# Ten groups of gathered tiles fetched row by row by SyncE instead of by GpSimd's indirect DMA

### What does this kernel compute?

```python
# layer 2, second application (gather_nodes "l2f")
h = jnp.einsum('ni,rio->rno', x, W)
msg = h[etype, src]                                 # one row of 128 per edge
sums = jax.ops.segment_sum(msg, dst * 8 + etype, num_segments=N * 8)
mean = sums / jnp.maximum(cnt, 1.0)[:, None]
...
# layers 1 and 3 (attention_edges "l1te" and "l3te")
alpha = jnp.einsum('ehd,ehd->eh', q[dst], k[src])   # k and v rows of one edge: 256 numbers
ex = jnp.exp(alpha - segment_max(alpha, dst)[dst])
agg = segment_sum(v[src] * (ex / segment_sum(ex, dst)[dst]), dst)
```

### Which lines change?

GpSimd skips four groups of four tiles in `l2f` and three in each walk. SyncE fetches those instead: for each of the 128 partitions it loads four row numbers into registers and issues four DMAs of one row each (512 bytes in `l2f`, 1,024 in the walks) into buffers of their own. In `l2f` the first 128 partitions come before the first window's stores, and nine more with each window; in a walk nine come with each batch, in 14 and a bit of every 18 batches. GpSimd's ring is counted over the groups that it still fetches. In `l3te` the unused `mf` and half of `weights` are dropped.

```diff
+def indices_of(nc, index, p, first, count, top):
+    _, values = nc.values_load_multi_w_load_instructions(
+        index[p:p + 1, first:first + count], engines=(mybir.EngineType.SP,), min_val=0, max_val=top,
...
+    return values
...
 # gather_nodes
+        singly = st.sb("singly", [P, 2, G, D])
+        alone = [S // G * k for k in (12, 22, 36, 50)]
+        pooled = [n for n in range(T // G) if n not in alone]
...
             @block.gpsimd
             def _(pool):
-                for t in range(MOST):
-                    n = t // G
-                    if t >= R and t % G == 0:
-                        pool.wait_ge(summed, t - R + G)
-                    pool.indirect_dma_start(rows[:, t % R, :], None, table, bass.IndirectOffsetOnAxis(index[:, t:t + 1], 0)) \
-                        .then_inc(gathered[n % (R // G)], 16)
+                for m, n in enumerate(pooled):
+                    if m >= R // G and n * G < MOST:
+                        pool.wait_ge(summed, G * (pooled[m - R // G] + 1))
+                    for t in range(n * G, min(n * G + G, MOST)):
+                        pool.indirect_dma_start(row_of(n, t % G), None, table,
+                                                bass.IndirectOffsetOnAxis(index[:, t:t + 1], 0)) \
+                            .then_inc(gathered[m % (R // G)], 16)
...
             @block.sync
             def _(sp):
+                def fetch_rows(first, last):
+                    for one in range(first, min(last, len(alone) * P)):
+                        j, p = one // P, one % P
+                        if p == 0 and j >= 2:
+                            sp.wait_ge(summed, G * (alone[j - 2] + 1))
+                        own_rows = indices_of(nc, index, p, alone[j] * G, G, table.shape[0] - 1)
+                        for i in range(G):
+                            sp.dma_start(singly[p:p + 1, j % 2, i, :], table[bass.ds(own_rows[i], 1), :]) \
+                                .then_inc(single_in[j % 2], 16)
+
                 nodes.load(sp)
+                fetch_rows(0, P)
                 for k in range(NW):
+                    fetch_rows(P + 9 * k, P + 9 * k + 9)
                     nodes.keep_h(sp, k)
                     nodes.keep_x(sp, k)
                     if k >= 1:
...
 # attention_edges
+        singly = st.sb("singly", [P, G, 2 * D])
+        alone = [GS * (18 * j + 15) + 1 for j in range(3)]
...
             @block.sync
             def _(sp):
+                def fetch_rows(first, last):
+                    for one in range(first, min(last, len(alone) * P)):
+                        j, p = one // P, one % P
+                        if p == 0 and j >= 1:
+                            sp.wait_ge(weighted, alone[j - 1] + 1)
+                        own_rows = indices_of(nc, g.src_i, p, alone[j] * G, G, NP - 1)
+                        for i in range(G):
+                            sp.dma_start(singly[p:p + 1, i, :], g.pair_d[bass.ds(own_rows[i], 1), :]) \
+                                .then_inc(single_in, 16)
+
...
                     sp.dma_start(ends[:, b, :, :], view(g.ends_d.tensor, s * S, [[0, HS], [TA, 2], [1, S]])) \
                         .then_inc(mask_in[b], 16)
+                    fetch_rows(s // 18 * P + min(P, 9 * (s % 18)), s // 18 * P + min(P, 9 * (s % 18) + 9))
                     if late and s >= LAG + 2:
                         o.store(sp, s - LAG - 2)
                         o.fetch(sp, s - LAG)
```

More of the change, by code:

```diff
@@ L86, in tiles_before @@
     return MOST if k == NW - 1 else k * (MOST - 1) // (NW - 2)
+def indices_of(nc, index, p, first, count, top):
+    _, values = nc.values_load_multi_w_load_instructions(
+        index[p:p + 1, first:first + count], engines=(mybir.EngineType.SP,), min_val=0, max_val=top,
+        skip_runtime_bounds_check_because="the tables hold row numbers of the table that they index")
+    return values
 def view(tensor, offset, pattern):
@@ L805, in gather_nodes, with row_of @@
         rows = st.sb("rows", [P, R, D])
+        singly = st.sb("singly", [P, 2, G, D])
         sel = st.sb("sel", [P, V, G, P])
+        alone = [S // G * k for k in (12, 22, 36, 50)]
+        pooled = [n for n in range(T // G) if n not in alone]
+        single_in = [sem(f"{name}_single{b}") for b in range(2)]
+        def row_of(n, i):
+            if n in alone:
+                return singly[:, alone.index(n) % 2, i, :]
+            return rows[:, pooled.index(n) % (R // G) * G + i, :]
         ps = [st.ps(f"ps{b}") for b in range(B)]
@@ L848, in _ @@
                         pe.wait_ge(sel_made, n + 1)
-                        if t < MOST:
-                            pe.wait_ge(gathered[n % (R // G)], 16 * (G * (n // (R // G)) + min(G, MOST - t)))
+                        if n in alone:
+                            pe.wait_ge(single_in[alone.index(n) % 2], 16 * G * P * (alone.index(n) // 2 + 1))
+                        elif t < MOST:
+                            m = pooled.index(n)
+                            pe.wait_ge(gathered[m % (R // G)], 16 * (G * (m // (R // G)) + min(G, MOST - t)))
                     if t % 2 == 0 and t >= B:
                         pe.wait_ge(added, t - B + 2)
-                    nc.tensor.matmul(ps[t % B][:, 0:D], sel[:, n % V, t % G, :], rows[:, t % R, :],
+                    nc.tensor.matmul(ps[t % B][:, 0:D], sel[:, n % V, t % G, :], row_of(n, t % G),
                                      start=True, stop=True).then_inc(summed, 1)
@@ L1501, in attention_edges, with rows_of @@
         rows = g.xh[:, 0:R * 2 * D].rearrange("p (r f) -> p r f", f=2 * D)
+        singly = st.sb("singly", [P, G, 2 * D])
+        alone = [GS * (18 * j + 15) + 1 for j in range(3)]
+        pooled = [n for n in range(T // G) if n not in alone]
+        single_in = sem(name + "_single")
+        def rows_of(n):
+            if n in alone:
+                return singly[:, :, :]
+            r = pooled.index(n) % RG * G
+            return rows[:, r:r + G, :]
         local = st.sb("local", [P, 2, S * P], BF16)
@@ L1520, in attention_edges @@
         ex = st.sb("ex", [P, P])
-        mf = st.sb("mf", [P, P])
-        weights = st.sb("weights", [P, 2, 2, S, HS])
+        mf = st.sb("mf", [P, P]) if first else None
+        weights = st.sb("weights", [P, 2, 2 if first else 1, S, HS])
         fall = st.sb("fall", [HS, 1])
@@ L1549, in _ @@
             def _(pool):
[L1550 to L1555, removed]
+                for m, n in enumerate(pooled):
+                    if m >= RG and n * G < MOST:
+                        pool.wait_ge(weighted, pooled[m - RG] + 1)
+                    for t in range(n * G, min(n * G + G, MOST)):
+                        pool.indirect_dma_start(rows_of(n)[:, t % G, :], None, g.pair_d,
+                                                bass.IndirectOffsetOnAxis(g.src_i[:, t:t + 1], 0)) \
+                            .then_inc(gathered[m % RG], 16)
             @block.sync
             def _(sp):
+                def fetch_rows(first, last):
[7 more added lines that the diff above has]
+                                .then_inc(single_in, 16)
                 if late:
@@ L1795, in product @@
                 def product(n):
-                    r = n % RG * G
-                    dve.wait_ge(gathered[n % RG], 16 * (G * (n // RG) + min(G, MOST - n * G)))
+                    if n in alone:
+                        dve.wait_ge(single_in, 16 * G * P * (alone.index(n) + 1))
+                    else:
+                        m = pooled.index(n)
+                        dve.wait_ge(gathered[m % RG], 16 * (G * (m // RG) + min(G, MOST - n * G)))
                     dve.wait_ge(looked, n + 1)
@@ L1801, in product @@
                     nc.vector.tensor_tensor(prod[:, n % 2, :, :], pq[n % 2][:, :].rearrange("p (s f) -> p s f", f=D),
-                                            rows[:, r:r + G, D:], ALU.mult).then_inc(used, 1)
+                                            rows_of(n)[:, :, D:], ALU.mult).then_inc(used, 1)
                 def reduce(n):
@@ L1907, in weigh @@
                 def weigh(n):
-                    k, r = n % GS * G, n % RG * G
+                    k = n % GS * G
                     dve.wait_ge(taken, n // GS + 1)
@@ L1912, in weigh @@
                     nc.vector.tensor_tensor(ve[:, n % V, :, 0:D].rearrange("p s (h d) -> p s h d", h=heads),
-                                            rows[:, r:r + G, 0:D].rearrange("p s (h d) -> p s h d", h=heads),
+                                            rows_of(n)[:, :, 0:D].rearrange("p s (h d) -> p s h d", h=heads),
                                             px[n // GS % 2][:, 0, k:k + G, 0:heads].unsqueeze(3).broadcast_to([P, G, heads, HD]),
```

### What did one profiled run look like?

The page is one execution under the profiler, slowest core; times in us unless marked ns, Lnnn a source line. Parts: engine busy times, 40 slices in busy tenths (PEclk is TensorE's granted clock), DMA queues, the critical chain, the costliest instruction groups (busy, mean ns, idle before and its releaser), DMA issues. The chain is left out here.

```text
span 6145.6 us, 90163 instructions
## 1 busy us (share of the span) xinstructions
PE 4273.8 (70%) x19028; PEld 3419.1 (56%) x19028; DVE 4081.2 (66%) x11899; ACT 1216.3 (20%) x3505; POOL 4082.1 (66%) x4195
## 2 busy tenths in 40 slices
PE   4687878757777777797877878444444457777776
PEld 3576767646666666444555555333333346666665
DVE  8455555548888887745666666344444448888886
ACT  5122222221111111351111111011111112222221
POOL 2477777757777774105777777577777757777772
PEclk9987777767776665998889898655555557777776
DMA  2444444434444444265455554322222254444443
GB/s 57 125 112 116 115 116 115 116 93 138 133 138 133 137 134 87 66 258 200 152 160 158 154 159 148 65 66 65 66 66 65 66 109 136 141 145 141 142 145 64
DMA packets 451977, 737.64 MB, mean 120 GB/s; under 512 B 103370, under 2 KB 309283, under 8 KB 444996
## 3 DMA queue, kind: packets, MB, share of 16 engines
q0 software_dynamic: 173296, 436.67, 27.4%
q1 hardware_dynamic: 269684, 289.63, 14.5%
q10 hardware_dynamic: 8592, 6.82, 0.5%
HBM read 613.74 MB, written 120.20 MB: 119 GB/s over the span
## 5 line engine op out<-in xcount | busy, mean ns | idle before, releaser
L1554 POOL DMA_INDIRECT xh<-pair_d,src_i x1658 | 1637.5, 988 | 583.4 <-issue 502.1
L2380 POOL DMA_INDIRECT l2e_rows<-msg_d,msg_i x829 | 798.0, 963 | 444.5 <-issue 229.4
L964 POOL DMA_INDIRECT l0e_rows<-node_d,src_i x832 | 790.2, 950 | 308.0 <-issue 226.5
L819 POOL DMA_INDIRECT l2f_rows<-msg_d,msg_i x829 | 785.8, 948 | 290.8 <-issue 241.1
L1119 PE MATMUL l0e_ps<-l0e_rows,l0e_sel 128*128 128x256 f32 x1664 | 754.1, 550 | 245.7 <-DVE early_acc L1184 180.7
L853 PE MATMUL l2f_ps<-l2f_rows,l2f_sel 128*128 128x128 f32 x1664 | 429.0, 424 | 580.4 <-DVE l2f_sel L872 340.8
L853 PEld LDWEIGHTS l2f_ps<-l2f_rows,l2f_sel 128*128 128x128 f32 x1664 | 374.2, 317 | 662.8 <-DVE l2f_sel L872 375.4
L2493 PE MATMUL l2e_ps<-l2e_rows,l2e_sel 128*128 128x256 f32 x1664 | 538.5, 450 | 184.1 <-DMA l2e_rows<-msg_d,msg_i 141.5
L1184 DVE TENSOR_TENSOR early_acc<-early_acc,l0e_ps 128x264 f32 x832 | 356.6, 429 | 436.5 <-PE l0e_ps L1120 222.9
L884 DVE TENSOR_TENSOR xh<-xh,l2f_ps 128x128 f32 x832 | 238.8, 287 | 516.7 <-PE l2f_ps L853 409.3
L2552 DVE TENSOR_TENSOR l_acc<-l_acc,l2e_ps 128x256 f32 x832 | 348.8, 419 | 302.6 <-PE l2e_ps L2493 299.5
(11 more groups left out here) (435 smaller groups left out, 7786.8 us busy)
## 6 DMA issues: line engine op xcount, KB each, us to landing
l0e_rows<-in_edge_attr_dram SPq DMA_DIRECT2D x832, 64.0 KB, 1.9
msg_d<-l2a_msg SPq DMA_DIRECT2D x50, 1024.0 KB
l1te_local<-local_d SPq DMA_DIRECT2D x52, 512.0 KB
l2e_local<-local_d SPq DMA_DIRECT2D x52, 512.0 KB
l3te_local<-local_d SPq DMA_DIRECT2D x52, 512.0 KB
xh<-pair_d,src_i POOLq DMA_INDIRECT x1658, 2.9
msg_d<-l2e_msg SPq DMA_DIRECT2D x50, 512.0 KB, 3.2
l0e_rows<-node_d,src_i POOLq DMA_INDIRECT x832, 2.7
```

The lines of the kernel that those rows point to most:

```text
L819: pool.indirect_dma_start(rows[:, t % R, :], None, table, bass.IndirectOffsetOnAxis(index[:, t:t + 1], 0)) \
L964: pool.indirect_dma_start(rows[:, t % R, 0:D], None, table, bass.IndirectOffsetOnAxis(g.src_i[:, t:t + 1], 0)).then_inc(gathered[t % R], 16)
L1554: pool.indirect_dma_start(rows[:, t % R, :], None, g.pair_d, bass.IndirectOffsetOnAxis(g.src_i[:, t:t + 1], 0)).then_inc(gathered[n % RG], 16)
L2380: pool.indirect_dma_start(rows[:, t % R, :], None, table, bass.IndirectOffsetOnAxis(index[:, t:t + 1], 0)).then_inc(gathered[t % R], 16)
```

### How long did it take before?

| what | value |
|---|---|
| time, median of 3 | 6148.11 us |
| the profiled execution: its own time, its span | 6147.64 us, 6145.6 us |
| mean granted TensorE clock | 0.737 of full speed |
| busy PE, DVE, ACT, POOL | 4273.8, 4081.2, 1216.3, 4082.1 us |
| GpSimd's gathers in the walks (L1554) | 1336.2 to 2420 us and 4980 to 6050 us, 1658 tiles, median 946 ns each and 0.30 us of issue between two |
| GpSimd's gathers in `l2f` (L819) | 3902.5 to 4939.7 us, 829 tiles |
| one batch: first walk, third layer's walk, one window in `l2f` | 20.4, 20.9, 20.0 us |
| SyncE's waits for `fall` in the walks (L1572, L1573) | 990.1 and 888.9 us |
| SyncE's waits in `l2f` (L719, L714) | 741.9 and 198.0 us |

### What happened to the run time?

The kernel now needs 27.4% more time.

The change makes the kernel slower: 7836.86 us (median of 9 runs) against 6148.07 us (median of 10 runs of the kernel before beside them), a ratio of 1.2743 with a 95% interval of 1.2729 to 1.2757. The forecast was 7880 us, in a range of 7350 to 8350 us. The profiled execution took 7842.78 us, its span is 7840.7 us. Before, its span was 6145.6 us.

A forecast was written before the change was run, and what follows sets the result against it. The prediction took SyncE's queue to pace the changed kernel, GpSimd having paced these stages before. 6148 + 750 (first walk) + 820 (layer 3's walk) + 250 (layer 2's second pass) - 40 = 7928 us, lowered to 7880; range 7350 to 8350 us.

The forecast's parts named there:

- GpSimd paces these stages: Touched stages: GpSimd paces them with 0.95 us gather and 0.30 us issue per tile; skipping 40 tiles saves at most 50 us.
- a row costs 2.2 us on SyncE: SyncE's queue: one register load and four DMAs, 0.83 + 3 x 0.52 = 2.4 us, perhaps 2.0, taken as 2.2.
- a discount for small transfers: SyncE's row price: 2.4 us by its parts, perhaps 2.0 for such small transfers, so 2.2 was taken.
- the rows stand in a loop with the local table: Walks: nine rows delay the table's load; batches take 38 us instead of 20.4 and 40 instead of 20.9, +750 and +820 us.
- the arrival of the table: Walks: the local table's load needs about 6 us to arrive, leaving only some 2 us free.
- a return of 40: Walks: the batches without rows give back perhaps 40 us.
- layer 2's second pass loses 250 us: Layer 2's second pass: some 190 + 100 us added, of which 40 return at the end, +250 us.
- the rows ahead of the first store: Layer 2's second pass: the first 128 rows end near 4185 us, where the first store left at 3998; some 190 us.
- the pace: Layer 2's second pass: each window costs SyncE 20 + 2.4 us instead of GpSimd's 20.0, 43 times; some 100 us.
- The strongest way to the other side: SyncE idles some 19 us a batch; were row DMAs almost free to issue, 6098 us; chance of faster 0.02.
- The sum: Whole kernel: 6148 + 750 + 820 + 250 - 40 = 7928 us.
- A further 48 us: Whole kernel: 7928 us lowered to 7880 us, since a row may be somewhat cheaper than 2.2 us.

### Why was the prediction right in its mechanism, and where its sizes were off?

**The main cause.** The kernel became 1689 us slower because the row fetches stand in SyncE's one queue between things that other engines wait for. In a walk, nine rows (36 DMAs and nine register loads, 21 us) are written between a batch's masks and the next batch's table of local destinations. VectorE needs that table before it can compute the value (`fall`) which releases SyncE's next masks, so the 21 us became part of a circle: 36.25 us a batch in the first walk instead of 20.4, 39.1 instead of 20.9 in layer 3's. With the same rows fetched at another point of the queue, just behind the load of the table, the batch took 22.03 us and the kernel 6710.1 us instead of 7836.9. That one move returns some 1130 of the 1689 us, with no DMA taken away. It shows that the order did it, not the load that 5,120 small DMAs put on the transfers. Most of what stays is SyncE's own time for the rows: layer 2's second pass still lost 327 us, and the walks 85 and 159 us, as their batches now take what the queue needs, 22.0 and some 24.6 us. The register loads are half of that price: with row addresses fixed and no loads, every DMA in its place, nine rows took 10.7 us instead of 21.0 and a batch of the first walk 26.7 us instead of 36.25.

**The claim that GpSimd paces these stages, and that the 40 gathers are worth at most 50 us.** It held in size. With each group fetched by a single DMA of fixed rows, GpSimd still relieved, the kernel took 6099.0 us against 6140.4, 41 us less by the medians and 47 by the ratio (30 to 64 by the interval). Layer 2's second pass gave 23 us for 16 tiles. The walks gave 6 and 10 us, where 12 tiles at 1.25 us are 15, and walks that were not touched moved by up to 7 us; that GpSimd alone paces the walks is not shown.

**The claim that a row costs 2.2 us on SyncE** (a row being one load of four row numbers and four DMAs). Measured: 2.29 us (548 DMAs, 137 rows, in 314.23 us). The parts were other than was taken. DMAs of one row follow each other every 0.44 us instead of 0.52 (four in 1.56 us, the last of them 0.23 long, so 1.33 / 3). But the load of four registers takes 567 ns in the median, where the one-register load of the kernel before took 278, and the first DMA comes some 0.96 us after the fourth of the row before (2.29 less 3 x 0.44) instead of 0.83. The two errors went against each other: the parts had made 2.4 us, and 2.2 was a discount for small transfers. The Trainium skill, "DMA: Bandwidth & Descriptors", section "Latency and other measured facts", gives a floor of about 600 ns for such a register load; the 567 ns lie just under it, the 278 ns of the kernel before far below it, and the measurement decides.

**The claim that the rows stand in a loop with the local table, 38 us a batch in the first walk and 40 in layer 3's.** The loop is as forecast. The term that was mis-sized is the arrival of the table. It was put at 6 us, from the very first load of layer 3's walk (issued at 4978.3, used at 4984.5 us). In a batch of the first walk after the change it took 3.4 us (issued at 1925.07, used at 1928.45), with a median of 3.8 us over those of that walk for which the trace has it; in layer 3's walk of a kernel whose walks were not changed the median was 5.2 us (3.8 to 6.5). So 6 us was near what a busy walk needs, and too much for one whose gathers stand still while VectorE waits: the 16 DMA engines were busy 29% of the first walk after the change and 47% before. That this is why the table comes sooner was not tried. From `fall` to the table's load it took 22.4 us instead of the 21.4 forecast, and from its use to the next `fall` 10.5 instead of 10.7. So a batch took 36.25 and 39.1 us.

The walks cost 645 and 727 us, 1372 together, where 750 and 820 less a return of 40, that is 1530, had been forecast. Of these 158 us some 105 are the shorter batches (43 batches times 15.85 and 18.2 us would be 682 and 783). The other 53 us are a return in the other batches that was larger than the 40 us forecast: 93 us. Part of it can be seen: the batches at the start of layer 3's walk, in which no nodes are stored yet, took only 36 us.

**The claim that layer 2's second pass loses 250 us.** It lost 328 us. The forecast had 190 us for the rows ahead of the first store and 100 us for the pace, less 40 that would return. The trace has 222, 144 and 38 us. The first term missed the nine rows that the first window has ahead of its store beside the 128 (20 us), and took a row at 2.2 instead of 2.29 us. The second took a window at 22.4 instead of 23.56 us. With the first group's 128 rows alone the kernel lost 142 us (144 by the trace): the first store left some 200 us late, GpSimd filled its ring meanwhile and stood still for 151 us, and 58 us were made good in the windows that followed. In the changed kernel nothing could be made good until the rows ran out, as SyncE's queue was full.

**The strongest way to the other side: 6098 us, if the DMAs cost almost nothing to issue.** It was rightly set aside. With row addresses fixed and the register loads gone, the cheapest row seen here was still 1.19 us, and the kernel took 6699.0 us in its one run. Only with one DMA for a whole group did the time come there (6099.0 us).

The sum was 7928 us, with the walks 158 us too dear and layer 2's second pass 78 us too cheap, so that it lay 80 us too high by the traces (91 us by the median of the runs). A further 48 us had been taken off because a row might be cheaper than 2.2 us; it was dearer. That 7880 came within 43 us of 7837 is in part luck: errors that went against each other, and a discount whose reason was wrong.

SyncE's queue in layer 2's second pass is a solid row of DMA issues after the change. The Trainium skill, "Perfetto Trace Analysis", section "What "DMA-bound" means", lists just this as one of the ways to be bound by DMA: the issuing engine's track is solid, and what fills it is the generation of descriptors and not the movement of data. The trace agrees: from the first window's store to the 42nd window's the 16 DMA engines were busy 21% of the time, while the queue that issues for them had no room left.

### What carries over to other kernels?

Idle time of a queue is not free room: ask what stands behind the new instructions in it, who waits for that, and whether what is waited for leads back to the queue's own next wait. Here SyncE was idle for 19 of 20.4 us, but the table that VectorE used 8.3 us after its issue took 3.4 to 6 us to arrive, so only about 2 to 5 us could be put ahead of it. Put work that nobody awaits behind the last load that somebody does, and price row-by-row fetches by the number of DMAs (here 0.3 us each with fixed addresses, and 0.57 with computed ones, their share of the register load included), not by their bytes.

### What did the runs show of the hardware that was not expected?

- The issue of a DMA of one row took 228 ns against about 330 ns for one of 64 KB on the same queue, a small difference for 1/64 or 1/128 of the bytes. Start to start it was 0.44 us with a computed address, and 0.30 us with a fixed one (36 in 10.7 us).
- Computed addresses cost about as much as the DMAs: 2.29 us a row with the load of its numbers, 1.19 us without. A register load of one value took 278 ns in the median in the kernel before; that of four values, from another partition for each row, took 567 ns. Whether the count or the partition makes the difference was not tried.
- 5,120 additional small DMAs did not measurably slow the gathers. With the rows behind the local load they filled the queue as before (20.1 us for 36), and a gather on GpSimd still took 947 ns in the median (946 before) and landed 2.9 us after its issue (2.9 before).
- In layer 2's second pass only a part of a delay ahead of SyncE's first store was made good. 68 us late (fixed addresses, with GpSimd spared 16 gathers) the stage took no longer than before; 202 us late it lost 144 us, and GpSimd stood still for 151 us with its ring of 32 tiles full.
